# Flamingo block on one core: the gated addition of x on TensorE, x1 copied out by ScalarE

### What does this kernel compute?

```python
# _ref: Mamba-like scan of ctx, gated by silu(z), z = layernorm(x); result is transposed to (B, L, DI)
x = x + jnp.tanh(g_xattn[0]) * _L0_xattn_ref(ctx_1024, _layernorm(x), ...)     # this sum is "x1"
# _ffn_ref: layernorm of x1, top 2 of 8 experts, mean of their relu outputs
x = x + jnp.tanh(g_ffn[0]) * _L0_ffn_ref(_layernorm(x), ...)
```

### Which lines change?

x is multiplied by the identity into the PSUM bank of a tile, y times a diagonal matrix of tanh(g) is added to it in the same bank, and ScalarE copies the sum to `x1`. VectorE's two operations of a tile's sum are dropped; its statistics are kept. ScalarE builds the diagonal once.

```diff
+        diag_g = sb("diag_g", [P, P])
@@ ScalarE
+            def copy_x1(b):
+                for t in range(NT):
+                    ps = await_slot(act, "yt", b, t)
+                    nc.scalar.activation(x1[:, b, t, :], ps, ACT.Copy).then_inc(free_of("yt", b, t), 1)
...
-                   "mid": mid, "normalize": normalize, "xt": copy_xnt, "expert": expert}
+                   "mid": mid, "yt": copy_x1, "normalize": normalize, "xt": copy_xnt, "expert": expert}
...
+            act.wait_ge(tanh_done, 1)
+            nc.scalar.activation(diag_g[:], ident[:], ACT.Copy, scale=tanh_g[:, 0:1]).then_inc(diag_made, 1)
@@ VectorE
             def residual(b):
-                for t in range(NT):
-                    ps = await_slot(dve, "yt", b, t)
-                    nc.vector.scalar_tensor_tensor(out=x1[:, b, t, :], in0=ps, scalar=tanh_g[:, 0:1],
-                                                   in1=xs[:, b, t, :], op0=ALU.mult,
-                                                   op1=ALU.add).then_inc(free_of("yt", b, t), 1)
                 for t in range(NT):
                     await_read(dve, "yt", b, t)
                     last = nc.vector.bn_stats(stats2[:, b, t, :], x1[:, b, t, :])
@@ TensorE
             def turn_y(b):
+                if b == 0:
+                    pe.wait_ge(ld_x, 16)
+                    pe.wait_ge(diag_made, 1)
+                for t in range(NT):
+                    ps = open_slot(pe, "yt", b, t)
+                    nc.tensor.matmul(ps, ident[:], xs[:, b, t, :], start=True, stop=False)
                 pe.wait_ge(yz_done, b + 1)
                 for t in range(NT):
-                    ps = open_slot(pe, "yt", b, t)
+                    ps = work[:, order["yt", b, t] % WORK, 0:L]
                     for h in range(H):
-                        ins = nc.tensor.transpose(ps[:, h * P:(h + 1) * P], yz[:, h, t * P:(t + 1) * P], ident[:])
+                        ins = nc.tensor.matmul(ps[:, h * P:(h + 1) * P], yz[:, h, t * P:(t + 1) * P], diag_g[:],
+                                               start=False, stop=(h == H - 1))
                     ins.then_inc(work_ready, 1)
```

More of the change, by code:

```diff
@@ L290, in flamingo_block @@
         masked = sem("masked")
+        diag_made = sem("diag_made")
         ld_eb, ld_ew, eb_moved = sem("ld_eb"), sem("ld_ew"), sem("eb_moved")
```

### What does the profiler show before the change?

The page is one execution under the profiler, slowest core; times in us unless marked ns, Lnnn a source line. Parts: engine busy times, 40 slices in busy tenths (PEclk is TensorE's granted clock), DMA queues, the critical chain, the costliest instruction groups (busy, mean ns, idle before and its releaser), DMA issues.

```text
span 199.9 us, 3015 instructions
## 1 busy us (share of the span) xinstructions
PE 175.3 (88%) x984; PEld 100.6 (50%) x984; DVE 174.8 (87%) x300; ACT 127.2 (64%) x282; POOL 122.4 (61%) x95
## 2 busy tenths in 40 slices
PE   8699996469865889899898999999999999899993
PEld 7269761024220134433465556566565666677761
DVE  0795999999999999969999979988898796699994
ACT  2487669998945445866578486567578473334552
POOL 0051339559964957976799999999999591200000
PEclk9999996559755558965899999999999999999999
DMA  5900334923511021050010417400000000001020
GB/s 190 352 17 3 92 92 134 358 68 105 160 50 52 0 71 37 1 156 0 3 56 0 107 43 183 144 0 0 0 3 2 0 0 5 0 26 50 28 84 26
DMA packets 18368, 13.49 MB, mean 67 GB/s; under 512 B 1864, under 2 KB 17712, under 8 KB 18224
## 3 DMA queue, kind: packets, MB, share of 16 engines
q1 hardware_dynamic: 17024, 12.19, 20.3%
q10 hardware_dynamic: 1328, 1.10, 1.8%
HBM read 9.08 MB, written 4.19 MB: 66 GB/s over the span
## 4 chain that ended last, share of the span: by engine, by line
PE 30%; POOL 20%; DVE 19%; issue 15%; ACT 8%; DMA 6%; POOLq 1%; SPq 1%; DVEq 0%; ACTq 0%
PE work L1154 10%; POOL state L581 9%; DVE state L852 7%; DVE du_ps L843 4%; DMA ctx<-ctxt 3%; PE du_ps L1067 3%; PE y_ps L1111 3%; PE du_ps L1035 3%; ACT da L632 2%; PE delta_ps L1067 2%; PE work L1051 2%; POOL vals_rest L499 2%; ACT gate_z L647 2%; DVE x L969 2%; DVE relus L921 2%
## 5 line engine op out<-in xcount | busy, mean ns | idle before, releaser
L581 POOL TENSOR_TENSOR state<-state,c_rep 128x1024 f32<-128x1024 f32 x31 | 73.3, 2373 | 17.8 <-DVE state L852 17.6
L852 DVE TENSOR_TENSOR_SCAN state<-da,du_ps 128x512 f32<-128x512 f32 x64 | 77.3, 1210 | 0.1
L632 ACT ACTIVATE da<-delta_ps,a_neg 128x256 f32<-128x256 f32 x128 | 53.2, 472 | 18.9 <-PE delta_ps L1067 14.8
L1154 PE MATMUL work<-ew,xnt 128*128 128x256 f32 x256 | 64.8, 385 | 0.4
L843 DVE TENSOR_TENSOR du_ps<-du_ps,b_rep 128x512 f32<-128x512 f32 x64 | 43.6, 682 | 7.2 <-PE du_ps L1067 5.7
L1154 PEld LDWEIGHTS work<-ew,xnt 128*128 128x128 f32 x256 | 44.6, 193 | 9.8 <-DVE relus L921 2.0
L736 ACT ACTIVATE relus<-work,mask 128x256 f32<-128x256 f32 x50 | 23.8, 475 | 31.2 <-PE work L1154 25.4
L1067 PE MATMUL du_ps<-stack,spread 96*128 96x512 bf16 x60 | 27.4, 457 | 11.4 <-DVE state L852 9.5
L1067 PE MATMUL delta_ps<-stack,spread 96*128 96x512 bf16 x60 | 27.5, 459 | 0.0
L1111 PE MATMUL y_ps<-state,gather 128*32 128x256 f32 x256 | 23.6, 451 | 0.0
L1067 PEld LDWEIGHTS du_ps<-stack,spread 96*128 96x128 bf16 x60 | 6.3, 104 | 29.9 <-DVE state L852 17.0
(11 more groups left out here) (104 smaller groups left out, 211.2 us busy)
## 6 DMA issues: line engine op xcount, KB each, us to landing
turn<-parts SPq DMA_DIRECT2D x9, 256.0 KB, 2.6
stack<-turn SPq DMA_DIRECT2D x18, 128.0 KB, 2.9
ew<-ew_in SPq DMA_DIRECT2D x1, 2048.0 KB, 8.0
xs<-x_in ACTq DMA_DIRECT2D x1, 1024.0 KB, 8.4
out<-x SPq DMA_DIRECT2D x8, 128.0 KB, 1.7
turn<-parts SPq DMA_DIRECT2D x6, 128.0 KB, 1.9
stack<-turn SPq DMA_DIRECT2D x12, 64.0 KB, 2.2
ctx<-ctxt SPq DMA_DIRECT2D x2, 256.0 KB, 4.5
```

What stands on the lines that cost most here:

```text
L581: nc.gpsimd.tensor_tensor(strips, strips, c_wide, ALU.mult).then_inc(scaled, 1)
L632: ins = nc.scalar.activation(da[:, m % DA_RING, cols], delta_ps[:, m % 2, cols], ACT.Exp, scale=a_neg[:, at:at + 1])
L852: nc.vector.tensor_tensor_scan(state[:, m // NU % RING, cols], da[:, m % DA_RING, :], du_ps[:, m % DU_RING, :], 0.0, ALU.mult, ALU.add).th ...
L1154: ins = nc.tensor.matmul(ps, xnt[:, b, t, k, :], ew[:, k, cols], start=(k == 0 and rows), stop=(k == 1))
```

### What were the times without the change?

| | before |
|---|---|
| median of 3 runs | 202.4 us (202.22 to 204.39) |
| profiled execution, its own time | 201.7 us |
| span in its profile | 199.9 us |
| PE, DVE busy | 175.3 us (88%), 174.8 us (87%) |
| ACT, POOL busy | 127.2 us (64%), 122.4 us (61%) |
| mean granted clock | 0.878 |

### Did it help?

The kernel now needs 1.3% more time.

The changed kernel took 205.13 us (median of 4 runs, 204.67 to 205.84) beside 203.39 us for the kernel before (4 runs, 202.22 to 204.41). The ratio is 1.0132, 95% interval [1.0078, 1.0187]: slower by 1.3%, 2.7 us. The two medians alone lie only 1.7 us apart, as two of the four executions before took 204.4 us; 18 later ones had a median of 202.23, 2.9 us under the changed kernel's. The profiled execution took 205.84 us with a span of 204.0 us, where before it was 201.7 and 199.9.

The account below looks back on a forecast made before the run. The prediction took TensorE (88% busy) and VectorE (87%) to bound the kernel together. Its terms, -0.5 for sample 0, +0.35 each for samples 2 and 3, +0.2 for TensorE, gave +0.4: 202.8 us, range 201.2 to 204.4.

Parts of the forecast that it names:

- TensorE and VectorE bound together, so VectorE's relief pays only where it doesn't then wait: Whole kernel: TensorE 88% and VectorE 87% busy, no stage on VectorE alone; 0.85 us of sums leaves VectorE in sample 0.
- the rival: Samples 0 to 2: 0.85 us off each VectorE-bound round, delays hidden in slack, 199.9 us; faster by over 1% had chance 0.12.
- An identity matmul costs 0.25 us (four 128x256 in 1.03): TensorE, x into the tiles' banks: eight added identity matmuls, about 0.25 us each at full clock.
- y's products take the transposes' time: TensorE in sample 3: y of tile 0 put at 0.38 us, y of tile 1 at 0.35.
- The first tile's y moves behind the freeing of the second bank: Samples 2 and 3: both tiles' y come behind TensorE's 0.43 us wait for ScalarE's relu; before, the first tile's came ahead.
- Sample 0 gains 0.5: Sample 0's sum: VectorE gains up to 0.85 us, ScalarE's copies ahead of the exponentials give part back; 0.5 taken off.
- Sample 1 even, samples 2 and 3 +0.35 each: Sample 1 unchanged; in samples 2 and 3 the second tile's statistics end 0.35 us later each.
- the forecast had 1.95: Sample 3, relu's end to statistics' end: about 1.95 us after the change, 1.6 before.
- TensorE's added time costs some 0.2 more, partly in gaps: TensorE's added work, partly in idle gaps, costs some 0.2 us beyond the terms by sample.

### Why was the prediction wrong: TensorE was the engine to spare, and its new work was mis-sized?

The forecast was 202.8 us, no change, within 201.2 to 204.4; the kernel took 205.13, slower by 1.3% [0.8%, 1.9%]. The change was put at +0.4 us and came to +2.7 by the ratio.

**The main cause, shown.** The change puts more work on TensorE between the moment at which the second PSUM bank of the y tiles is freed and TensorE's next `du_ps` matmul. TensorE makes the inputs of VectorE's scans with these matmuls, one behind the other in its list. It had no slack up to the second of them (3.49 us behind the first before, 3.50 after, in sample 1), so it handed its whole delay on. In samples 1 and 2 the stretch from the freed bank to the next `du_ps` matmul grew from 0.33 us to 1.48 and 1.49, and the scans fell behind by 1.15 and 1.16 us. The 1.15 us are three parts, each measured by a pair of kernels that differ in it alone:

- 0.45 us by the order: both banks are opened before any y is made, so the first tile's y, which used to be done while TensorE waited for ScalarE's relu, now comes behind it. With the changed kernel put back to a tile at a time, the kernel took 203.72 us, ratio 1.0055 [1.002, 1.0089].
- 0.42 us by the second tile's identity matmul, the difference in the same places when the identity matmuls of x were left out (the first tile's lies ahead of the stretch). The total didn't show it: 204.86 us, ratio 1.0162 [1.0081, 1.0242].
- 0.28 us by products in place of the second tile's transposes: a float32 matmul leaves two records and two weight loads, a float32 transpose one. A tile takes 0.55 us as products and 0.28 as transposes.

Sample 3, which ends with the experts of the last sample behind it, has the same three parts, about 1.15 us, less 0.31 that the relief of VectorE gives: +0.85. Samples 1 to 3 sum to 3.2 us between the profiled executions; the runs' ratio gives 2.7.

**Sample 0 stays open.** Its granted clock is 0.70 on the mean between 70 and 80 us in both kernels, and the transposes' 1.11 us became 2.08 + 1.64. Over four scans the changed kernel lost 0.53 us there. Three scans further it had lost nothing (15.25 us for 15.33), with TensorE at a granted clock of 1.00 where the kernel before had 0.68. In the executions that weren't profiled neither the parts nor the clock by stretch were seen, so how the 2.7 us divide there isn't shown.

The Trainium skill, on "Perfetto Trace Analysis", section "Transposes", says that a logical transposition should be made with transpose and not with a standard matmul, as transposes skip the arithmetic. The traces here agree: 0.28 against 0.55 us for a tile. In "TensorE: Matmul & The Clock Gate", section "Terms", the same skill puts the transpose mode at four times the speed for FP32; in these tiles of two 128x128 blocks it is a factor of two (0.55 over 0.28), and the measurement decides.

**Point by point.**

- *TensorE and VectorE bound together, so VectorE's relief pays only where it doesn't then wait.* Right where the clock lets it be read. With y transposed as before and only the read moved to ScalarE (x and tanh g left out), the kernel took 201.32 us, ratio 0.9942: 0.77 us gained in sample 0, 0.31 in sample 3, none in samples 1 and 2. So the rival, 0.85 us off in each of samples 0 to 2 to 199.9 us, didn't hold in samples 1 and 2 even without TensorE's added work.
- *An identity matmul costs 0.25 us (four 128x256 in 1.03).* Wrong size. The row's count of 4 is of records, and two records are one matmul, so the row's four are two matmuls. It cost 0.42 us.
- *y's products take the transposes' time.* This was taken without a word, with 0.38 and 0.35 us for the tiles. Wrong by 0.28 us for each tile.
- *The first tile's y moves behind the freeing of the second bank.* Right as a mechanism, and it was the largest part.
- *Sample 0 gains 0.5.* Not seen: the profiled executions show a loss of 0.53 up to the 26th scan and a gain of 0.08 up to the 29th. TensorE's added work was priced at the full clock; where it stands, from 72.8 to 76.2 us, the granted clock was 0.54.
- *Sample 1 even, samples 2 and 3 +0.35 each.* They lost 1.15, 1.16 and 0.85. This is the step that failed most. In samples 1 and 2 the delay was followed only along the statistics, through VectorE's next free moment, and not along TensorE's own list. The statistics made the first scan behind the y tiles 0.39 and 0.85 us late; the rest came at later scans, in sample 1 as 0.88 us in which VectorE waited for the second `du_ps` matmul, which TensorE reached late by its whole delay. With VectorE as the reader in place of ScalarE, the scans of samples 1 and 2 fell behind by the same 1.15 and 1.16 us. In sample 3 the path was right and its terms too small: from the end of the relu to the end of the statistics it took 2.52 us (174.50 to 177.02), where the forecast had 1.95.
- *TensorE's added time costs some 0.2 more, partly in gaps.* Much too small; samples 1 and 2 alone paid 2.3 us.

### What carries over to other kernels?

Before an operation is moved onto TensorE, count its records there: in float32 a product is two records where a transpose is one, and a row's count is of records, not of matmuls. Then look at what stands behind it in TensorE's own list; in two samples the 1.15 us put between a freed bank and the next matmul that feeds a scan were paid in full, though the first scan behind them was less late. And when two tiles need two buffers in turn, do the first tile's work before waiting for the second's buffer: hoisting both opens to the front cost 0.24 us with the shorter work and 0.45 with the longer.

### What did the runs show of the hardware?

At the full clock a 128x256 float32 product holds TensorE for about 0.42 us (the difference with and without it), and two 128x128 float32 transposes into one bank for 0.28 us where two products take 0.55. ScalarE's copy of a 128x256 tile out of PSUM is 0.39 us alone and two take 0.83, near VectorE's 0.44 (two in 0.87). The gap from the end of ScalarE's relu to the first TensorE record that it releases was 0.05 to 0.10 us in these kernels (110.34 to 110.39 before, 111.33 to 111.39 after, 110.84 to 110.94 with both banks opened first), so the hand-off itself is small beside the work.
